# Selective scan: products with B by matmul against diagonals laid out by DMA, products with C split between GpSimd and TensorE with ScalarE

**Trace summary.** How to read it: one execution, slowest core, us unless ns; L and a number is a source line. 1 busy time by engine, 2 the same in 40 slices (tenths; PEclk the granted TensorE clock), 3 DMA queues, 4 the chain that set the end, 5 groups by cost and what they waited for, 6 DMA issues and landing times. The chain is left out here.

```text
span 26328.3 us, 441002 instructions
## 1 busy us (share of the span) xinstructions
PE 24250.9 (92%) x150944; PEld 17914.1 (68%) x150944; DVE 22430.6 (85%) x22384; ACT 21136.1 (80%) x41992; POOL 20375.4 (77%) x13385
## 2 busy tenths in 40 slices
PE   8999989998899988999889998899988999889998
PEld 4688646886468864688646886468864688646886
DVE  6799867998679986799867998679986799867998
ACT  5799757997579975799757997579975799757997
POOL 3699846998369984699836998369983699836998
PEclk9999999999999999999999999999999999999999
DMA  0111101111011110111101111011110111101111
GB/s 9 35 51 50 44 6 36 51 51 44 6 36 51 51 44 6 36 51 51 44 6 36 50 51 44 5 36 51 51 44 5 36 51 51 44 5 36 51 51 44
DMA packets 650166, 986.83 MB, mean 37 GB/s; under 512 B 204448, under 2 KB 221728, under 8 KB 644640
## 3 DMA queue, kind: packets, MB, share of 16 engines
q1 hardware_dynamic: 647904, 957.96, 12.7%
HBM read 890.60 MB, written 67.11 MB: 36 GB/s over the span
## 5 line engine op out<-in xcount | busy, mean ns | idle before, releaser
L1453 DVE TENSOR_TENSOR_SCAN arena<-arena,ps 128x512 f32<-128x512 f32 x12288 | 14606.2, 1258 | 161.7 <-PE ps L1616 123.8
L1853 ACT ACTIVATE arena<-arena 128x512 f32<-128x512 f32 x12288 | 8415.9, 720 | 80.7 <-PE ps L1655 80.5
L2070 POOL TENSOR_TENSOR arena<-arena 128x1536 f32<-128x1536 f32 x2304 | 7985.0, 3478 | 9.0 <-ACT arena L1885 8.6
L1655 PE MATMUL ps<-ident,arena 128*128 128x128 f32 x49152 | 6598.3, 274 | 24.5 <-POOL arena L2070 10.1
L1655 PEld LDWEIGHTS ps<-ident,arena 128*128 128x128 f32 x49152 | 5589.1, 141 | 556.9 <-issue 447.7
L1608 PE MATMUL ps<-arena 128*128 128x128 f32 x24576 | 3187.2, 279 | 362.4 <-DVE arena L1453 362.0
L1608 PEld LDWEIGHTS ps<-arena 128*128 128x128 f32 x24576 | 2926.8, 192 | 668.2 <-DVE arena L1453 470.3
L1616 PE MATMUL ps<-ident,arena 128*128 128x128 f32 x18432 | 2657.8, 275 | 161.4 <-DVE arena L1453 156.1
L1616 PE MATMUL ps<-ident,scaled 128*128 128x128 f32 x18432 | 2620.3, 274 | 78.8 <-DVE arena L1453 77.5
L2070 POOL TENSOR_TENSOR arena<-arena,spare 128x1536 f32<-128x1536 f32 x768 | 2666.0, 3471 | 27.1 <-ACT arena L1885 11.0
L1616 PEld LDWEIGHTS ps<-ident,arena 128*128 128x128 f32 x18432 | 2093.6, 141 | 595.0 <-DVE arena L1453 405.9
(11 more groups left out here) (203 smaller groups left out, 37364.6 us busy)
## 6 DMA issues: line engine op xcount, KB each, us to landing
arena<-rows SPq DMA_DIRECT2D x2304, 256.0 KB, 3.1
spare<-rows SPq DMA_DIRECT2D x768, 256.0 KB, 3.1
arena<-x SPq DMA_DIRECT2D x18, 1536.0 KB, 13.0
x<-arena SPq DMA_DIRECT2D x16, 1536.0 KB, 10.7
arena<-x SPq DMA_DIRECT2D x64, 384.0 KB, 8.4
out<-arena SPq DMA_DIRECT2D x64, 384.0 KB, 3.0
rows<-xd SPq DMA_DIRECT2D x256, 64.0 KB, 1.6
arena<-L_conv_fc_w SPq DMA_DIRECT2D x16, 576.0 KB, 5.3
```

Source lines behind the costliest of these rows:

```text
L1453: nc.vector.tensor_tensor_scan(flip(states(b, n, t)), flip(states(b, n, t)), flip(bank(b, n, t)), carry[:, k, N2 * n + t:N2 * n + t + 1], ...
L1655: ins = nc.tensor.matmul(m.ps[:, t, j * 128:(j + 1) * 128], states(b, n, t)[:, j * 128:(j + 1) * 128], m.ident[:, :], start=(n == SUMS[t][ ...
L1853: nc.scalar.activation(states(b, n, t), delta[:, b % 2, t, :], ACT.Exp, scale=aneg[:, b // NT, t, n:n + 1]).then_inc(at["da_ready"], 1)
L2070: nc.gpsimd.tensor_tensor(out, out, each, ALU.mult).then_inc(at["hp_ready"], 1)
```

**Starting point.**

| | before |
|---|---|
| time, median of 3 runs | 26326.8 us (26324.11 to 26329.33) |
| span of the profiled execution | 26328.3 us |
| PE (TensorE matmul) busy | 24250.9 us (92%) |
| DVE (VectorE) busy | 22430.6 us (85%) |
| ACT (ScalarE) busy | 21136.1 us (80%) |
| POOL (GpSimd) busy | 20375.4 us (77%) |
| DMA moved | 986.83 MB, mean 37 GB/s |

**Reference program.**

```python
# x has 8 samples of 64 x 64 x 192; layers L0 (SSD and MLP), L2 and L3 (depthwise convolutions) are left out here
def _ss2d(x, in_proj_w, conv_w, conv_b, x_proj_weight, dt_projs_weight, dt_projs_bias, A_logs, Ds, ...):
    ...
    xs = jnp.concatenate([x_hwwh, jnp.flip(x_hwwh, axis=-1)], axis=1)     # 4 directions of L = 4096 positions
    x_dbl = jnp.einsum('bkdl,kcd->bkcl', xs, x_proj_weight)
    dts, Bs, Cs = jnp.split(x_dbl, [R, R + N], axis=2)                    # R = 12, N = 16 states
    dts = jnp.einsum('bkrl,kdr->bkdl', dts, dt_projs_weight)              # Din = 384 channels
    A = -jnp.exp(A_logs).reshape(4, Din, N)
    delta = jax.nn.softplus(dts + dt_projs_bias[None, :, :, None])

    def step(h, inp):
        u_l, d_l, B_l, C_l = inp
        dA = jnp.exp(d_l[..., None] * A)
        dBu = d_l[..., None] * B_l[:, :, None, :] * u_l[..., None]
        h = dA * h + dBu
        y = jnp.sum(h * C_l[:, :, None, :], axis=-1)
        return (h, y)
    ...
    _, ys = jax.lax.scan(step, h0, inputs)
    out_y = jnp.moveaxis(ys, 0, -1) + xs * Ds.reshape(4, Din)[None, :, :, None]
    ...
```

**Change tried.** All 16 states' products with B are now made by the fp32 matmul of the turned tile against a diagonal matrix. The diagonals are no longer built by ScalarE: the columns of B and C, turned in fp32 by TensorE, are written by DMA onto the diagonal positions of a zeroed DRAM tensor (`spread`, 4 groups of 4 states per block, in pieces of 16 bytes) and each group is read back as one tile of 128 x 2048 fp32 (1 MB), in which the diagonal of one state is every fourth column. The scaling on ScalarE and GpSimd is gone. Of the products with C, 12 states stay on GpSimd; the other 4 (4, 7, 11, 14) leave VectorE: TensorE turns the scanned states into one of two PSUM banks (`lay_aside`), ScalarE scales them by the column of C while it copies them out (`weigh`), and TensorE adds them to the sum in PSUM by an fp32 matmul with the identity (`add_weighed`). The split of B and C rows into two bf16 parts, and the matmuls that subtract, select and spread them, are gone. The softplus keeps its steps, with its values in SBUF in place of PSUM after the first ones. The four engines' orders of work and the ring of C rows (5 in place of 4) are new. The diff, cut to its core (the lists of the order of work left out):

```diff
-        self.sel = sb("sel", [P, 32], BF16)
-        self.minus = sb("minus", [P, 32], BF16)
...
-        self.cols = sb("cols", [128, 2, T // 128, NS])[:, :, :, :]
+        self.cols = sb("cols", [128, 2, T // 128, 2 * NS])[:, :, :, :]
...
-def constants(m):
+def constants(m, spread):
     nc = m.nc
-    with Stage(nc, "filled", "cut", "grouped") as (filled, cut, grouped), nc.Block() as block:
+    m.start(0)
+    zeros = m.take(spread.shape[3])
+    with Stage(nc, "filled", "cleared", "grouped") as (filled, cleared, grouped), nc.Block() as block:
+        @block.sync
+        def _(sp):
+            sp.wait_ge(filled, 2)
+            for i in range(2):
+                for g in range(spread.shape[1]):
+                    sp.dma_start(spread[i, g], zeros).then_inc(cleared, 16)
+            sp.wait_ge(cleared, 32 * spread.shape[1])
...
-POOL_C = (0, 1, 2, 4, 5, 6, 8, 9, 10, 12, 13, 14)
-DVE_C = tuple(n for n in range(NS) if n not in POOL_C)
-DIAGONAL = (2, 6, 10, 14)
-SCALED = tuple(n for n in range(NS) if n not in DIAGONAL)
-POOL_PIECES = {0: (3,), 1: (2, 3), 3: (3,), 4: (2, 3), 5: (3,), 7: (2, 3), 8: (2, 3), 9: (3,), 11: (2, 3), 12: (3,), 13: (2, 3), 15: (2, 3)}
-BY_POOL = tuple((n, j) for n in SCALED for j in range(4) if j in POOL_PIECES.get(n, ()))
-BY_ACT = tuple((n, j) for n in SCALED for j in range(4) if j not in POOL_PIECES.get(n, ()))
-SUMS = ((0, 1, 2, 4, 3, 5, 6, 8, 7, 9, 10, 11, 12, 13, 15, 14),
-        (0, 1, 2, 4, 3, 6, 5, 8, 7, 9, 10, 11, 12, 13, 14, 15),
-        (0, 1, 2, 3, 4, 5, 6, 8, 7, 9, 10, 11, 13, 12, 14, 15))
+ACT_C = (4, 7, 11, 14)
+POOL_C = tuple(n for n in range(NS) if n not in ACT_C)
 BLOCKS = NT * K4
-RC = 4
+RC = 5
 HS = 6
+HR = 4
 N4 = T // 128
+PARTS4 = 4
+GROUPS = NS // PARTS4
+ROWS44 = 2 * NS + DTR
+SUMS = ((0, 2, 1, 3, 6, 5, 8, 9, 10, 12, 13, 15),
+        (0, 1, 2, 5, 3, 6, 9, 8, 10, 12, 13, 15),
+        (0, 1, 2, 3, 5, 8, 6, 9, 10, 12, 13, 15))
+BANK_ENDS = (15, 14, 15)
...
     cbc = [m.take(T) for _ in range(RC - 1)] + [m.spare]
+    y_turned = [m.take(T) for _ in range(2)]
     delta = m.take(2, N2, T)
-    du = m.take(2, N2, T)
+    du = m.take(N2, T)
     hs = m.take(HS, N2 * T)
     turned = [m.take(N4, D2) for _ in range(2)]
-    scaled = (m.scaled, m.take(N4, D2))
-    y_turned = m.take(T)
-    diagonals = [m.take(N4, 128) for _ in range(2)]
+    diagonals = [m.take(N4, 128 * PARTS4).rearrange("p j (c n) -> p j c n", n=PARTS4) for _ in range(2)]
     assert m.top <= 6 * SLOT, m.top
+    weighed = m.scaled
     xd, sp_e = m.xd, m.sp_e
-    m.start(SLOTS)
-    m.take(2 * T, parts=P)
-    parts = m.take(T, parts=P).bitcast(BF16).rearrange("p (a b) -> p a b", a=2)
-    assert m.top == SLOTS * SLOT + K4 * D2
-    b_cols = m.cols
+    rows_cols = m.cols
...
+    def diagonal_rows(b, g):
+
+        return bass.AP(spread.tensor, spread[b % 2, g, 0, 0:1].offset,
+                       [[N4 * 128 * PARTS4 + PARTS4, 128], [128 * PARTS4, N4], [1, PARTS4]])
+
+    aside_no = numbers(ASIDE_USES, 9 + N4 * len(ACT_C))
+
+    def aside(b, what):
+        return m.ps[:, ASIDE + aside_no[b, what] % 2, :]
...
-            def times_c(b, n):
-                if not exists(b):
-                    return
-                g = NS * b + n
-                dve.wait_ge(at["scanned"], N2 * (g + 1))
-                dve.wait_ge(at["saved"], g + 1)
-                dve.wait_ge(at["c_mm"], nth(b, n, DVE_C) + 1)
-                out = three(hs[:, g % HS, :])
-                each = m.ps[:, CB:CB + 1, :].broadcast_to([128, N2, T])
-                nc.vector.tensor_tensor(out, out, each, ALU.mult).then_inc(at["hc_ready"], 1)
-
             def correct(b, t):
                 if not exists(b):
                     return
-                u = N2 * b + t
-                dve.wait_ge(at["sp_act"], 5 * u + 4)
-                if u:
-                    dve.wait_ge(at["sp_pool"], 3 * u - 1)
-                nc.vector.scalar_tensor_tensor(sp_e, sp_w, 1.0, m.ps[:, AH, :], ALU.subtract,
-                                               ALU.subtract).then_inc(at["sp_dve"], 1)
+                dve.wait_ge(at["sp_act"], 3 * (N2 * b + t) + 2)
+                nc.vector.scalar_tensor_tensor(sp_e, sp_w, 1.0, sp_e, ALU.subtract, ALU.subtract).then_inc(at["sp_less"], 1)
...
-            def subtract(b):
-
+            def free_aside(b, what):
+
+                no = aside_no[b, what]
+                if no >= 2:
+                    pe.wait_ge(at["aside_out"], no - 1)
+
+            def rows_of(b):
+                if not exists(b):
+                    return
+                free_aside(b, "rows")
+                if b >= 2 * NT:
+                    pe.wait_ge(at["xpw_in"], 32 * (b // NT - 1))
+                for t in range(N2):
+                    ins = nc.tensor.matmul(shaped(b, aside(b, "rows")[0:ROWS44, :]), xpw[:, b // NT % 2, t, :], block_of(b, xc, t),
+                                           start=(t == 0), stop=(t == N2 - 1))
+                ins.then_inc(at["aside_mm"], 1)
+
+            def turn_rows(b):
+                if not exists(b):
+                    return
+                free_aside(b, "cols")
+                pe.wait_ge(at["aside_out"], taken(b, "rows"))
+                for c in range(N4):
+                    ins = nc.tensor.transpose(aside(b, "cols")[:, c * 2 * NS:(c + 1) * 2 * NS], xd[0:2 * NS, c * 128:(c + 1) * 128],
+                                              m.ident[0:2 * NS, 0:2 * NS])
+                ins.then_inc(at["aside_mm"], 1)
+
+            def delta_of(b, t):
                 if not exists(b):
                     return
                 if b == 0:
-                    keep_busy(m, 0, 10)
-                pe.wait_ge(at["mid_out"], b + 1)
-                nc.tensor.matmul(m.ps[0:2 * NS, AH, :], m.ident[0:2 * NS, 0:2 * NS], xd[0:2 * NS, :], start=True, stop=False)
-                nc.tensor.matmul(m.ps[0:2 * NS, AH, :], m.minus[:, :], parts[0:P, b % 2, :], start=False,
-                                 stop=True).then_inc(at["sub_mm"], 1)
...
-                if n in DIAGONAL:
-                    no = nth(b, n, DIAGONAL)
-                    pe.wait_ge(at["diag_out"], N4 * (no + 1))
-                    pe.wait_ge(at["turn_out"], (N4 + 1) * (b + 1))
-                    for j in range(N4):
-                        ins = nc.tensor.matmul(bank(b, n, t)[:, j * 128:(j + 1) * 128], turned[b % 2][:, j, t * 128:(t + 1) * 128],
-                                               diagonals[no % 2][:, j, :], start=True, stop=True)
-                    ins.then_inc(at["back_mm"], 1)
-                    return
-                pe.wait_ge(at["scaled_act"], pieces_of(b, n, BY_ACT))
-                if n in POOL_PIECES:
-                    pe.wait_ge(at["scaled_pool"], pieces_of(b, n, BY_POOL))
+                if n == 0 and t == 0:
+                    pe.wait_ge(at["aside_out"], max(taken(b, f"turn{j}") for j in range(N4)))
+                group = GROUPS * b + n // PARTS4
+                if n % PARTS4 == 0 and t == 0:
+                    pe.wait_ge(at[D_IN[group % 2]], 16 * (group // 2 + 1))
                 for j in range(N4):
-                    ins = nc.tensor.transpose(bank(b, n, t)[:, j * 128:(j + 1) * 128],
-                                              scaled[nth(b, n, SCALED) % 2][:, j, t * 128:(t + 1) * 128], m.ident[:, :])
+                    ins = nc.tensor.matmul(bank(t)[:, j * 128:(j + 1) * 128], turned[b % 2][:, j, t * 128:(t + 1) * 128],
+                                           diagonals[group % 2][:, j, :, n % PARTS4], start=True, stop=True)
                 ins.then_inc(at["back_mm"], 1)
...
-            def spread_c(b, n):
-                if not exists(b):
-                    return
-                pe.wait_ge(at["parts_out"], b + 1)
-                if nth(b, n, DVE_C):
-                    pe.wait_ge(at["hc_ready"], nth(b, n, DVE_C))
-                nc.tensor.matmul(m.ps[:, CB, :], m.sel[:, NS + n:NS + n + 1].broadcast_to([P, 128]),
-                                 parts[0:P, b % 2, :], start=True, stop=True).then_inc(at["c_mm"], 1)
+            def lay_aside(b, n, j):
+
+                if not exists(b):
+                    return
+                free_aside(b, f"states{n}.{j}")
+                pe.wait_ge(at["scanned"], N2 * (NS * b + n + 1))
+                for t in range(N2):
+                    ins = nc.tensor.transpose(aside(b, f"states{n}.{j}")[:, t * 128:(t + 1) * 128],
+                                              states(b, n, t)[:, j * 128:(j + 1) * 128], m.ident[:, :])
+                ins.then_inc(at["aside_mm"], 1)
+
+            def add_weighed(b, n, j):
+
+                if not exists(b):
+                    return
+                h = N4 * nth(b, n, ACT_C) + j
+                pe.wait_ge(at["aside_out"], taken(b, f"states{n}.{j}"))
+                for t in range(N2):
+                    ins = nc.tensor.matmul(m.ps[:, t, j * 128:(j + 1) * 128], m.ident[:, :], weighed[:, h % HR, t * 128:(t + 1) * 128],
```

(299 more changed lines are left out.)

542 lines of the change are left out of this document (199 added, 343 removed), and 4 rows, old and new, of the table ASIDE_USES.

**Effect.** New time over old: 1.639, so slower.

| | before | after |
|---|---|---|
| time, median of 4 runs | 26328.07 us (26324.11 to 26331.96) | 43149.19 us (43132.84 to 43150.8) |
| ratio after / before | | 1.639, 95% interval 1.6366 to 1.6413 |

The kernel became 16,821 us slower, 65.7 us for each of the 256 blocks; the forecast was 32,700 us with a range of 31,600 to 34,300.

What follows compares the result with a forecast made beforehand. TensorE was taken to bound the kernel: 62.5 + 16.6 + 10.7 - 2 = 87.8 us a block, 89.5 with waits, against 64.9; 24.6 x 256 = 6,300 us more plus some 50 for clearing: about 32,700 us, range 31,600 to 34,300.

Steps and rivals of the forecast that it cites:

- VectorE, ScalarE and GpSimd are unloaded, and all that counts lands on TensorE: In the scan, VectorE loses 6.9 us a block, ScalarE and GpSimd lose the scaling; TensorE has only 2.4 us to spare.
- The strongest case for a faster kernel: Two-pass matmuls overlap better, TensorE stays below VectorE's 59 us; block about 60 us, run about 25,100 us; chance of faster 0.02.
- A product with B by fp32 matmul takes 0.895 us a tile, against 0.44 for transposes: On TensorE, 36 tiles of twelve states change from transposes to two-pass matmuls: 36 x 0.46 = 16.6 us a block.
- the strided moving operand: In the product with B, named among risks that could add a few us a block and stretch the range upward.
- waits of TensorE: Waits on the two turning banks and on scans, taking TensorE's 87.8 us a block to 89.5 us.
- 16.6 x 256 = 4,250 us: TensorE's added cost for 36 tiles going from transposes to matmuls, 16.6 us a block, over 256 blocks.
- The four states that leave VectorE cost 48 identity matmuls of 2 x 0.112 us, 10.7 us a block: On TensorE, four C states exchange 48 transposes for 48 others and add 48 two-pass identity matmuls: 10.7 us.
- the matmuls that were dropped: On TensorE, spreading C and splitting the rows go, an estimated saving of 2 us a block.
- 62.5 + 10.7 - 2 = 71.2 us a block: TensorE's 62.5 us share of a block before, plus 10.7 for identity matmuls, less 2 for dropped spreading and splitting.
- The clearing of the DRAM tensor: Done once for the DRAM tensor that holds the diagonals, some 50 us more.
- Transfers stay hidden: Diagonals add 4 MB of reads a block to some 3 MB; DMA share only 0.18, so transfers were expected to stay hidden.
- the writes in 16-byte pieces: DMA pieces of 16 bytes, named among risks that could add a few us a block and stretch the range upward.

**Why the prediction was wrong.**

The direction and the engine were right and the size was wrong: 16,800 us were lost where 6,400 were forecast. The main cause of the measured outcome is that the moving operand of the product with B (the diagonal, 128 columns to a pass) is read at a step of four fp32, 16 bytes, at which TensorE needs twice the time: 1.80 us for a tile where adjacent columns take 0.89. A tile is 128 channels times 512 positions of one state; its product is made by four fp32 matmuls, each recorded as two passes of 128 columns, where a transpose is one pass. A block has 48 tiles. With 128 adjacent columns of the same tile in its place, and every transfer and instruction kept, the kernel took 31782.12 us in place of 43149.19; the step alone costs 11,367 of the 16,821 us.

- *VectorE, ScalarE and GpSimd are unloaded, and all that counts lands on TensorE.* Right. In the scan they went from 99% busy to 48, 48 and 41%, TensorE from 96% to 100%, at full clock both times. The strongest case for a faster kernel, that TensorE would stay below VectorE's 59 us a block, was far off.
- *A product with B by fp32 matmul takes 0.895 us a tile, against 0.44 for transposes.* This is the step that failed: the tile took 1.80 us. The duration was read from the diagonal matmuls of the kernel before, whose operand was contiguous, and carried over to an operand of another layout. The prediction had named the strided moving operand, but as something worth a few us a block; it is worth 0.90 us on each of 48 tiles, 43 us a block. That holds for the 12 tiles a block that were diagonal products before as well, which the sum had left unchanged. The two passes themselves were sized rightly: with adjacent columns the tile took 0.89 us, and a block 86.5 us where 89.5 had been forecast, 1.7 of them for waits of TensorE, which showed none in 1000 us of the scan. Turning 36 of the 48 tiles back into transposes, from there, took off 3,757 us, 14.7 us a block, against 16.6 x 256 = 4,250 us reckoned; 1.0 of the missing 1.9 us a block is TensorE waiting again.
- *The four states that leave VectorE cost 48 identity matmuls of 2 x 0.112 us, 10.7 us a block.* The timeline after bears the size out: six passes in 0.69 us, so 0.115 us each. It was not taken away by itself. With both larger parts removed (adjacent columns, and transposes for 12 states) the kernel still took 28024.91 us, 1,696 us above the kernel before; these matmuls, the matmuls that were dropped (an estimated 2 us a block) and the slack that the kernel before had are in that rest together. The forecast's terms for them, 62.5 + 10.7 - 2 = 71.2 us a block, lie close to the 71.9 us measured in that run, but how the rest divides among them stays open. The clearing of the DRAM tensor, taken at 50 us (the author's estimate, which no row shows), is a small part of it: the first load of x is issued 24.6 us after the start in place of 4.9, and the long row of matmuls that opens the first layer starts at 58.0 us in place of 38.5, so the clearing cost some 20 us.
- *Transfers stay hidden.* Right. TensorE was busy through 1000 us of the scan with no wait for the diagonal loads, though a 1 MB load comes four times a block; the DMA share went from 0.18 to 0.19 in the long blocks, and with adjacent columns to 0.30 without holding TensorE up. Nor did the writes in 16-byte pieces hold it up. Their price lies elsewhere: they place the diagonals of four states side by side, and so make the 16-byte step.

How the step sets the rate was measured at four steps, all with the same number of instructions and the same transfers:

| step of the moving operand, fp32 | one tile, 8 passes | time of the kernel |
|---|---|---|
| 1 (4 bytes) | 0.89 us | 31782.12 us |
| 2 (8 bytes) | 0.91 us | 32001.09 us |
| 3 (12 bytes) | 1.38 us | 37762.49 us |
| 4 (16 bytes), the change as made | 1.80 us | 43149.19 us |

From a step of two on, the tile takes 0.455, 0.46 and 0.45 us for each fp32 of the step; from one to two it hardly changes (0.89 and 0.91). An estimate of 0.45 us times the step, and not less than 0.90, gives 0.90, 0.90, 1.35 and 1.80 us. It is fitted to these four tiles, and no run shows what makes TensorE slower, nor what a step above four costs.

That nothing else of the change is needed for the effect was shown from the other side: the kernel before, with only its own ScalarE-built diagonals stored at a step of four fp32, went from 26334.49 to 28602.7 us. Twelve tiles a block x 0.90 us is 10.8 us; the block grew by 9.2 us (64.9 to 74.1), as TensorE had some idle time to use up first.

**What to carry to other kernels.**

A duration read from a trace holds for that instruction with that layout; when a change keeps the operation and its shape but alters the step of an operand, its cost has to be read or measured at the new step (here 0.895 us a tile became 1.80). For the fp32 moving operand of a TensorE matmul, keep the step at one or two where the layout leaves the choice (the tile took 0.89 us at one, 0.91 at two, 1.38 at three and 1.80 at four), and choose the layout of a transfer by its busiest reader, not by the size of its pieces. And where all engines are 96 to 99% busy, count the passes that a move adds to the engine that receives the work before counting what the others save: even with adjacent columns this change cost 5,453 us.

**What the runs showed of the hardware.**

- TensorE's passes of 128 columns, at the full granted clock, took 0.111 to 0.112 us with an fp32 moving operand at a step of 1, 0.114 at 2, 0.173 at 3 and 0.225 at 4.
- Transposes and identity matmuls between these passes all but kept their pace (0.115 us each beside 0.11): the slowdown showed only in the instruction with the step, at 0.225.
- ScalarE writing 128 columns at a step of four fp32 took a median of 517 ns in place of 395.
- DMA wrote 8 KB onto the diagonal of a DRAM tensor in 512 pieces of 16 bytes with a median of 7.0 us from issue to landing, and read 1 MB back with a median of 4.8 us.
